# Attention probabilities turned by VectorE and DRAM instead of TensorE, and the sums of |w| spread over the batches

## The diff under test

Tiles 0 to 6 of each batch (0 to 4 in the last) are no longer turned by TensorE. ScalarE writes their probabilities with the blocks interleaved, a step of `i + 1` elements between neighbours of one block. VectorE turns them in place in squares of 32x32. Four transfers, one for each group of 32 partitions, store them in DRAM with the squares exchanged, and one transfer loads them back as whole rows. ScalarE and VectorE then split them from SBUF, and the matmuls with C read them as weights with the step of `i + 1` elements. The scores of tile `it` now wait for the exponential of tile `it - 2`. Tile 7, and tiles 5 and 6 of the last batch, go over TensorE as before.

W1 and W2 are loaded in one piece each per batch, over the second half of the raw x, and ScalarE sums each piece; the last batch therefore keeps its raw x and computes its first scores like the other batches. The next batch's x is loaded one step later. The first chunk of x1 is loaded by the sync engine.

```diff
--- before.py
+++ after.py
@@ -53,14 +54,9 @@
 SUMS = 8
 
 
-STREAMS = 16
-SLOTS = 4
-SUM_AT = {("exp", 0): (0,), ("exp", 1): (1,), ("exp", 2): (2, 3), ("y", 1, 0): (4,), ("y", 1, 1): (5,),
-          ("y", 1, 2): (6,), ("diag", 3): (7, 8), ("diag", 4): (9,), ("exp", 5): (10, 11),
-          ("exp", 6): (12, 13), ("diag", 6): (14,), ("exp", 7): (15,)}
 NWQ = 4
 
-X_AT = (1, 2, 3, 4)
+X_AT = (2, 3, 4, 5)
 LAG = 2
 LAST_LAG = 3
 TR_AT = 10
...
@@ -88,8 +83,10 @@
 
 MAIN_USE = {name: n for n, name in enumerate(main_bank_order())}
 MAIN_PER = len(MAIN_USE) // 2
-TR_USE = {name: n for n, name in enumerate((i, g) for i in range(NT) for g in range(i // 4 + 1))}
-TR_PER = len(TR_USE) // 2
+NTURN = NT - 1
+ON_PE_LAST = 5
+Q = 32
+NQ = P // Q
 
 
 def main_use(name):
@@ -97,8 +94,19 @@
     return MAIN_USE[name] % 2, MAIN_USE[name] // 2
 
 
-def tr_use(name):
-    return TR_USE[name] % 2, TR_USE[name] // 2
+def on_pe(i, last):
+
+    return i >= (ON_PE_LAST if last else NTURN)
+
+
+def tr_use(b, i, last):
+
+    return b + (i - ON_PE_LAST if last else 0)
+
+
+def spaced(tile, i):
+
+    return tile[:, i % 2, 0:(i + 1) * P].rearrange("p (m k) -> p k m", m=P)
 
 
 def score_spans(it):
...
@@ -362,6 +377,9 @@
 
                     sp.wait_ge(xT_ready, b * NXC)
                     sp.wait_ge(score_full[0], (b - 1) * (NT // 2) + 1)
+                if c >= 2:
+
+                    sp.wait_ge(abs_summed, (b - 1) * 2 + c - 1)
                 sp.dma_start(xT_raw[:, :, t], xT_view[b, :, :, t]).then_inc(raw_loaded, 16)
 
             def store_v(b, i):
@@ -388,6 +406,28 @@
 
                     sp.wait_ge(rest_ready, b * NT + i - 3)
                     load_shifted(b, i, 1, v_next, next_landed)
+
+            def p_view(i):
+                n = (i + 1) * P
+                return p_turned[i % 2, 0:P * n].rearrange("(r j g m) -> g j r m", r=NQ, j=Q, g=NQ)
+
+            def store_p(b, i):
+
+                sp.wait_ge(p_turns, b * NTURN + i + 1)
+                n = (i + 1) * P
+                for g in range(NQ):
+                    if g == NQ - 1 and i >= 2:
+
+                        wait_full(sp, b, ("av", i - 2))
+                    sp.dma_start(p_view(i)[g], probs[g * Q:(g + 1) * Q, i % 2, 0:n].rearrange(
+                        "j (r m) -> j r m", r=NQ)).then_inc(p_stored, 16)
+
+            def load_p(b, i):
+
+                sp.wait_ge(p_stored, (b * NTURN + i + 1) * NQ * 16)
+                n = (i + 1) * P
+                sp.dma_start(pT_lo[:, i % 2, 0:n].bitcast(F32),
+                             p_turned[i % 2, 0:P * n].rearrange("(p n) -> p n", p=P)).then_inc(p_landed, 16)
 
             def batch(b, last):
 
@@ -400,16 +440,27 @@
                 shifts(b, 2)
                 for i in range(1, 4):
                     load_rows(b, i)
+
+                sp.wait_ge(xT_ready, (b + 1) * NXC)
+                for j in range(2):
+                    stream(b, j)
                 if last:
                     sp.dma_start(b1_col[:], b1).then_inc(mlp_loaded, 16)
                     sp.dma_start(b2_row[:], b2.partition_broadcast(P)).then_inc(mlp_loaded, 16)
                 for it in range(NT):
-                    if last and it == 0:
-
-                        sp.wait_ge(xT_ready, (b + 1) * NXC)
+                    if last and it == NT - 3:
+
+                        sp.wait_ge(abs_summed, 2 * B)
+                        x1_chunk = x1_dram.rearrange("(c t p) d -> c p t d", p=P, t=CT)
+                        sp.dma_start(x1[:, 0], x1_chunk[0]).then_inc(x1_loaded[0], 16)
                     if it + LEAD < NT:
                         store_v(b, it + LEAD)
+                    if it >= 1 and not on_pe(it - 1, last):
+                        load_p(b, it - 1)
+                    if it + LEAD < NT:
                         shifts(b, it + LEAD)
+                    if not last and it in X_AT:
+                        load_xT(b + 1, X_AT.index(it))
                     if it >= 4:
                         load_rows(b, it)
                     if last and it == NT - 2:
@@ -420,8 +471,8 @@
                             sp.dma_start(w1_raw[:, :, f], w1_view[:, :, f]).then_inc(w1_loaded[q], 16)
                     if it >= 3:
                         store(b, it - 3)
-                    if not last and it in X_AT:
-                        load_xT(b + 1, X_AT.index(it))
+                    if not on_pe(it, last):
+                        store_p(b, it)
                 if last:
 
                     sp.wait_ge(score_full[(NT - 1) % 2], B * (NT // 2))
@@ -447,6 +498,11 @@
             def store(b, i):
                 sp.wait_ge(x1_ready, b * NT + i + 1)
                 sp.dma_start(x1_view[b, i], rows[:, i % 4, :]).then_inc(x1_stored[i % 4], 16)
+
+            def stream(b, j):
+
+                t = slice((2 + j) * XC, (3 + j) * XC)
+                sp.dma_start(xT_raw[:, :, t], pieces[j][b]).then_inc(stream_loaded[j], 16)
 
             for c in range(KD):
                 sp.dma_start(wqT_raw[:, c, :], wqT[c * P:(c + 1) * P, :]).then_inc(q_loaded[c], 16)
...
@@ -525,8 +581,8 @@
                                    stop=(e == KD - 1))
                 mm.then_inc(score_full[0], 1)
 
-            def scores(b, it, last):
-                if it == NT // 2 or it == (0 if last else 1):
+            def scores(b, it):
+                if it in (1, NT // 2):
 
                     for e in (KD - 2, KD - 1):
                         wait_taken(pe, b, ("y", it // (NT // 2), e))
@@ -534,6 +590,9 @@
 
                 if it % 2 == 1:
                     pe.wait_ge(xT_ready, b * NXC + it * P // XC + 1)
+                if it >= 2:
+
+                    pe.wait_ge(probs_ready, b * NT + it - 1)
                 q = slice(it % (NT // 2) * P, (it % (NT // 2) + 1) * P)
                 ps = score_ps[it % 2][:, score_at(it):]
                 for a, z in score_spans(it):
@@ -541,14 +600,20 @@
                         (yT_hi, xT_hi), (yT_hi, xT_lo), (yT_lo, xT_hi))])
                 mm.then_inc(score_full[it % 2], 1)
 
-            def values(b, i):
+            def values(b, i, last):
                 s = main_free(b, ("av", i))
 
-                for g in range(i // 4 + 1):
-                    t, k = tr_use((i, g))
-                    pe.wait_ge(tr_taken[t], b * TR_PER + k + 1 + FREE)
+                if on_pe(i, last):
+                    for taken in tr_taken:
+                        pe.wait_ge(taken, tr_use(b, i, last) + 1 + FREE)
+                else:
+                    pe.wait_ge(p_split, b * NTURN + i + 1)
                 pe.wait_ge(c_ready, b * NT + i + 1)
-                product(main_ps[s], [(p[:, i % 2, j * P:(j + 1) * P], c[:, j, :]) for j in range(i + 1)
+
+                def block(p, j):
+                    return p[:, i % 2, j * P:(j + 1) * P] if on_pe(i, last) else spaced(p, i)[:, j]
+
+                product(main_ps[s], [(block(p, j), c[:, j, :]) for j in range(i + 1)
                                      for p, c in ((pT_hi, c_hi), (pT_hi, c_lo), (pT_lo, c_hi))]).then_inc(
                                          main_full[s], 1)
 
@@ -560,16 +625,16 @@
                         y_half(b, it // (NT // 2))
                     if it + LEAD < NT:
                         v_tile(b, it + LEAD)
-                    if it >= 1:
-                        transposes(b, it - 1)
-                    if it == 0 and not last:
+                    if it >= 1 and on_pe(it - 1, last):
+                        transposes(b, it - 1, last)
+                    if it == 0:
                         first_scores(b)
                     else:
-                        scores(b, it, last)
+                        scores(b, it)
                     if it >= 2:
-                        values(b, it - 2)
-                transposes(b, NT - 1)
-                values(b, NT - 2)
+                        values(b, it - 2, last)
+                transposes(b, NT - 1, last)
+                values(b, NT - 2, last)
                 if last:
 
 
...
@@ -643,29 +708,28 @@
                                 if last and it == 0:
                                     c_high(b, C_Y[it])
                                 c_high(b, C_Y[it] + 1)
-                            if last:
-                                sum_abs(name)
-                        if last and it == 0:
-
-                            act.wait_ge(xT_ready, B * NXC)
-                            for n in range(SLOTS):
-                                stream(n)
-                    if it >= 1:
-                        probs_hi(b, it - 1)
+                            if name == ("y", 1, 1):
+                                sum_abs(b, 1)
+                    if it >= 1 and (it == NT - 1 or on_pe(it - 1, last)):
+                        probs_hi(b, it - 1, last)
                         scale_diag(b, it - 1)
-                        if last:
-                            sum_abs(("diag", it - 1))
 
                     act.wait_ge(max_ready, b * NT + it + 1)
```

(131 more changed lines are left out.)

## The program it belongs to

```python
# x: (8, 1024, 512); one attention layer, then one feed-forward layer
q, k, v = split(x @ W_qkv + b_qkv, 3)
A = softmax(causal(q @ k.T / sqrt(512)))
C = w0 * v_prev + w1 * v + w2 * v_next        # v_prev, v_next: v shifted by one row
x1 = layernorm(x + A @ C - diag(A)[:, None] * (w2 * v_next))

def ternary(w):                               # needs the mean of |w| over all of w
    scale = maximum(mean(abs(w)), 1e-8)
    return clip(round(w / scale), -1, 1)
h = gelu(x1 @ ternary(W1).T + b1)             # W1: (2048, 512)
out = layernorm(x1 + h @ ternary(W2).T + b2)  # W2: (512, 2048)
```

## The kernel as it stood

| | |
|---|---|
| median of 3 runs | 1747.67 us (1747.3 to 1749.65) |
| the profiled execution's own time | 1745.26 us |
| its span in the trace | 1743.4 us |
| busy: TensorE, its weight loads, VectorE, ScalarE, GpSimd | 1730.0, 1445.5, 1256.4, 509.8, 583.6 us |
| TensorE's share of the chain of waits that ended last | 95% |
| transfers | 172.00 MB, mean 99 GB/s |

### Its profile

How to read it: one execution, slowest core, us unless ns; L and a number is a source line. 1 busy time by engine, 2 the same in 40 slices (tenths; PEclk the granted TensorE clock), 3 DMA queues, 4 the chain that set the end, 5 groups by cost and what they waited for, 6 DMA issues and landing times.

```text
span 1743.4 us, 23522 instructions
## 1 busy us (share of the span) xinstructions
PE 1730.0 (99%) x8008; PEld 1445.5 (83%) x8008; DVE 1256.4 (72%) x2413; ACT 509.8 (29%) x867; POOL 583.6 (33%) x596
## 2 busy tenths in 40 slices
PE   9999999999999999999999999999999999999998
PEld 8888888888888888778888888888888888888887
DVE  7777868676777868578876777667766776677673
ACT  4333334233333334254312221222122212221221
POOL 3645565563645465461221112111211121112110
PEclk9999999999999999999999999999999999999999
DMA  7524252433434252676012021201120212021201
GB/s 264 164 96 156 82 182 90 160 117 120 156 106 159 77 170 90 211 258 226 25 49 73 24 72 48 72 24 72 48 72 24 72 48 72 24 72 48 72 0 49
DMA packets 97362, 172.00 MB, mean 99 GB/s; under 512 B 7218, under 2 KB 22834, under 8 KB 97332
## 3 DMA queue, kind: packets, MB, share of 16 engines
q1 hardware_dynamic: 92468, 159.29, 27.2%
q10 hardware_dynamic: 4432, 10.49, 1.8%
q0 software_dynamic: 432, 1.84, 0.3%
HBM read 121.25 MB, written 50.34 MB: 98 GB/s over the span
## 4 chain that ended last, share of the span: by engine, by line
PE 95%; DVE 2%; DMA 1%; ACT 1%; issue 0%; POOL 0%; ACTq 0%; SPq 0%; POOLq 0%; DVEq 0%
PE psum L482 40%; PE psum L1110 26%; PE psum L1124 26%; PE psum L517 2%; DMA v_rows<-v 1%; DMA v_next<-v_rows 0%; PE psum L524 0%; DVE hid_lo L1255 0%; DVE c_sum L871 0%; PE psum L608 0%; DVE w_below L261 0%; PE psum L610 0%; DMA wqT_raw<-wqT_in 0%; ACT stage L723 0%; DVE w2t L263 0%
## 5 line engine op out<-in xcount | busy, mean ns | idle before, releaser
L1124 PE MATMUL psum<-w2t,hid_hi 128*128 128x512 f32 x1024 | 398.6, 389 | 0.9 <-DVE hid_lo L1255 0.9
L1110 PE MATMUL psum<-x1T_hi,weights 128*128 128x512 f32 x1024 | 399.1, 390 | 0.0
L1110 PE MATMUL psum<-x1T_lo,weights 128*128 128x512 f32 x1024 | 398.5, 389 | 0.0
L1124 PE MATMUL psum<-w2t,hid_lo 128*128 128x512 f32 x1024 | 398.4, 389 | 0.0
L1162 ACT ACTIVATE hid<-psum,b_col 128x512 f32<-128x512 f32 x256 | 176.6, 690 | 707.0 <-PE psum L1110 707.0
L1253 DVE CAST hid_hi<-hid 128x512 fp32r<-128x512 f32 x240 | 115.7, 482 | 238.4 <-ACT hid L1162 237.5
L1124 PEld LDWEIGHTS psum<-w2t,hid_hi 128*128 128x128 f32 x1024 | 192.0, 188 | 41.5 <-issue 1.3
L1110 PEld LDWEIGHTS psum<-x1T_hi,weights 128*128 128x128 f32 x1024 | 192.2, 188 | 40.2 <-DVE weights L263 0.4
L1124 PEld LDWEIGHTS psum<-w2t,hid_lo 128*128 128x128 f32 x1024 | 192.3, 188 | 39.9
L1110 PEld LDWEIGHTS psum<-x1T_lo,weights 128*128 128x128 f32 x1024 | 192.3, 188 | 39.7
L1197 POOL TENSOR_TENSOR var_eps<-mean_var,pool_const 128x1 f32<-128x1 f32 x64 | 21.7, 339 | 562.9 <-DVE mean_var L1269 562.9
(11 more groups left out here) (113 smaller groups left out, 2733.3 us busy)
## 6 DMA issues: line engine op xcount, KB each, us to landing
v_rows<-v SPq DMA_DIRECT2D x64, 256.0 KB, 2.6
v_prev<-v_rows SPq DMA_DIRECT2D x64, 256.0 KB, 2.6
v_next<-v_rows SPq DMA_DIRECT2D x64, 256.0 KB, 3.0
rows<-x_in SPq DMA_DIRECT2D x64, 256.0 KB, 3.8
x_scratch<-rows SPq DMA_DIRECT2D x64, 256.0 KB, 2.0
stage<-xT_in SPq DMA_DIRECT2D x30, 512.0 KB, 5.1
stage<-x_scratch SPq DMA_DIRECT2D x15, 1024.0 KB, 5.4
out<-stage SPq DMA_DIRECT2D x15, 1024.0 KB, 4.2
```

Of the source, the lines that this page charges most:

```text
L1110: mm = pe.matmul(main_ps[f % 2], w1t[:, d, f * P:(f + 1) * P], part[:, u, d, :], start=(d == 0 and part is x1T_hi), stop=(d == KD - 1 and ...
L1124: mm = pe.matmul(out_ps[t], part[:, f % 4, t * P:(t + 1) * P], w2t[:, f, :], start=(f == 0 and part is hid_hi), stop=(f == KF - 1 and part ...
```

## Expected

The prediction took attention to be bound by TensorE, working in fixed order almost without a gap. Removing 25.8 us and adding 8 us of waits gave about 18 us faster, 1730 us, range 1718 to 1775.

## Timing with the edit

Run time went up by 7.1%.

The changed kernel took 1870.14 us, the median of four runs (1865.25 to 1875.95), against 1747.49 us before: 1.0706 times as long, with a 95% interval of 1.0688 to 1.0724. It is 122.7 us slower.

What follows compares the result with a forecast made beforehand.

Steps and rivals of the forecast that it cites:

- The work removed from TensorE: On TensorE's path, 211 transpositions of tiles 0 to 6 go, 0.11 us each, saving 23.2 us.
- The last batch's wait: In the last batch, scores begin from the short first product, removing one 2.6 us wait for the low part of y.
- The stepped weight loads: On TensorE, they should stay hidden: a 128-column matmul with its load took 0.11 us, a 512-column one 0.23 us.
- Off TensorE's path as long as VectorE keeps up: VectorE's turn of 128 to 896 columns takes 0.2 to 1.2 us, off TensorE's path if VectorE keeps up.
- TensorE's waits: For the added round trip, about 1 us of TensorE wait per batch, 8 us in all.
- Tile 0 as the tightest: Tile 0 has least room: 9.4 us from first scores to product with C, 3.8 us beside the transfers, just enough.
- The strongest way to slower: In-order sync, ScalarE and VectorE queues stall on each landing, 1 us per turned tile, 61 us, about 1783 us; slower 0.36.

## Looking back

### Why the prediction was wrong

The prediction was 1730 us, about 18 us faster. The measured time was 1870.14 us, 122.7 us slower. Point by point:

**The work removed from TensorE: right.** It put 211 transpositions at 23.2 us. With the sums of |w| spread alone the kernel took 1741.55 us, and with the transpositions gone as well, the split at its old place and neither turn nor trip, 1720.37 us: 21.2 us less. The last batch's wait was put at 2.6 us, and the whole of that half gained 5.5 us.

**The stepped weight loads: nearly right.** They were to stay hidden behind the matmul. At full granted clock the matmuls of the products with C of a late tile came 0.236 us apart, and 0.227 us with neighbouring elements; those of tile 3 came 0.245 and 0.229 us apart. The median weight load of the low part rose from 188 to 304 ns. With the blocks side by side, so without these steps, TensorE was busy for 11.0 us less than in the changed kernel (1750.8 against 1761.8) at the same mean granted clock, 0.977; the prediction had put this term at nothing.

**"Off TensorE's path as long as VectorE keeps up": this step failed.** The prediction priced the turn by its length (1.2 us for the longest, which took 1.87), took the trip as a latency with 9.4 us of room at tile 0, and put TensorE's waits at 8 us; TensorE was idle for 107.1 us of the span, and for 13.4 us before. It never held VectorE's step against TensorE's. It also left out that the change moves the split of tile `i - 1` into its high and low part, and the scaling of `v_next` that ScalarE does behind the high part, behind the exponential and the row maximum of tile `i`, to give the trip time. In the kernel with all tiles on TensorE and the sums of |w| spread, VectorE's row maxima of steps 5, 6 and 7 already follow each other 9.07 and 8.90 us apart in a batch, and VectorE is busy for 8.76 and 8.54 us of this; TensorE just doesn't feel it. What is added there is felt. The same two distances, and the times:

| tiles 0 to 6 | row maxima of steps 5 to 6, 6 to 7, us | time, us |
|---|---|---|
| turned by TensorE, sums of \|w\| spread | 9.07, 8.90 | 1741.55 |
| not turned, split at its old place | 9.10, 8.79 | 1720.37 |
| not turned, split at the later place | 10.95, 10.98 | 1773.51 |
| turned by VectorE in steps, later place, no trip | 12.26, 12.75 | 1814.34 |
| trip, later place, no turn and no steps | 16.70, 10.96 | 1849.33 |
| the changed kernel | 16.24, 12.79 | 1870.14 |

Tile numbers count from 0, so these are the steps of the tiles with 768, 896 and 1024 keys.

**The main cause, therefore:** VectorE works in order, and in the late steps of a batch its step has become longer than TensorE's. Three things lengthen it. The later place alone costs 53.1 us (1773.51 against 1720.37): in VectorE's order the low part waits for ScalarE, which waits for VectorE's own row maximum, and the rows of the output wait for GpSimd, which waits for ScalarE's scaled `v_next` (24.4 and 15.7 us from 40 to 790 us of the span). TensorE pays for this at the end of the batch, where it waits for the exponential of tile 7: 31.2 us in eight times. On top, turn and steps cost 40.8 us, and the trip 75.8 us, each taken alone; both together cost 96.6 us, as part of the one hides in the wait for the other. A batch, from one first row maximum to the next, takes 114.0 us in the changed kernel and 95.1 us with the split at its old place and neither turn nor trip (means of seven). Of these 18.9 us, 12.4 lie between the row maxima of tiles 4 and 7, and the rest in other steps. In the changed kernel VectorE itself waited (total us, times, longest; from 40 to 790 us, nearly seven of the eight batches):

```profile
DVE pT_lo L907 <- ACT pT_hi L747: 44.3, 14, 5.5
...
DVE probs L887 <- ACT probs L723: 31.1, 35, 1.6
```

The first line is the landing at tiles 0 and 4, which stops everything behind it; the second is the turn, which waits for its exponential. How much of the trip's share is its place in the sync engine's order (with the trip but no turn, the stores went out 4.8 us after the exponential at tile 4 of one batch) and how much the transfers themselves was not tried.

**Tile 0 as the tightest: its landing was late, but its own product did not pay.** In the batch whose first scores begin at 268.23 us its product began at 278.15 us without a wait, and only in the first batch did it wait, 2.6 us. But VectorE stood still for 2.59 us at its low part, worked on without a gap, and so took a tile of v out late, for which TensorE then waited 2.09 us, up to 287.98 us:

```profile
277.66 0.29 DVE L907 TENSOR_TENSOR pT_lo<-pT_lo,pT_hi 128x128 fp32r<-128x128 f32 x1 [2.59 <-ACT pT_hi L747]
```

These waits for v are 15.6 us over all batches, about 2 us in each where the prediction had 1 us, and 6.3 us in the kernel with the turn and the steps but without the trip. The larger waits were those for the products of tiles 4 and 5, and for tile 7, which isn't turned by VectorE at all and waited for its exponential. With tiles 4 to 6 back on TensorE 39.7 of the 128.6 us over 1741.55 us were left.

**The strongest way to slower had the right direction and too low a price.** It named in-order queues that stall on each landing, at 1 us for each turned tile, 61 us. There are 54 turned tiles, not 61, and the loss over 1720.37 us is 149.8 us, 2.8 us a tile. It left out VectorE's own step, and the clock:

```profile
216.00:221.00 5.00, 5.00 (x23) 3.94 (x21) 4.29 (x12) 0.93 (x1) 2.78 (x4) 1.00 0.41 131
221.20:225.40 4.20, 0.00 (x0) 0.00 (x0) 3.38 (x3) 2.08 (x4) 2.04 (x2) 0.81 0.30 96
225.50:230.50 5.00, 5.00 (x12) 3.94 (x13) 4.80 (x7) 0.89 (x2) 4.39 (x3) 0.50 0.64 202
```

These are three stretches of the changed kernel, before, in and behind TensorE's wait of 4.31 us for the low part of tile 5 (us; its length; busy time of TensorE, weight loads, VectorE, ScalarE, GpSimd; granted clock; transfers). Behind the wait the clock is 0.50, the lower of its two levels (1.2 GHz for 2.4), and twelve matmuls take the 5 us. This is why TensorE is busy for longer with less to do. Against the kernel with the split at its old place and neither turn nor trip, the span grew by 149.0 us, of which 53.4 us are longer busy time (1761.8 against 1708.4) and 95.6 us idle time. With the blocks side by side, so without stepped weight loads, 42.4 us of longer busy time are still there; the lower clock is the only cause of it that the traces show.

### What to carry to other kernels

Before work is moved off the limiting engine, hold the receiving engine's step against the limiting engine's, stage by stage: 72% busy over the whole hid a step of 9 us with nothing to spare. On an in-order engine an instruction costs its length and also the wait that it brings into the order, with all that stands behind it; a split that used to find its data ready, and the scaling that goes with it, cost 53 us by moving to where they had to wait. And idle time of TensorE is paid again in part where the granted clock falls behind it.

### What the runs showed of the hardware

A step between elements slows ScalarE's writes and VectorE's turn, but not at first. With a step of two elements (8 bytes) the exponential of 256 columns took 488 ns, and 475 ns without the step; with seven (28 bytes) that of 896 columns took 1826 ns, and 1011 ns without; the turn of 896 columns 1866 and 1112 ns. The Trainium skill, in Advanced Engine Details and Errata, SBUF Cachelines, says that at least two accesses must fall into one 16-byte line for full speed; these numbers agree.

VectorE's instructions with two inputs in SBUF varied with what GpSimd did: the diagonal of 128 columns took 0.27 us in one step and 1.30 us in another of the same batch, and the low part of 512 columns 1524 ns from SBUF in the changed kernel and 649 ns, also from SBUF, with the blocks side by side, against 682 ns from PSUM in the kernel before. Of the 64 diagonals in the changed kernel, the 16 with no GpSimd instruction beside them took 0.27 to 0.37 us. The Trainium skill, in SBUF — State Buffer, Who interferes with whom, says that such an instruction contends with a GpSimd instruction that reads SBUF; the spread agrees, though no run here took GpSimd's work away.
